# Value products moved ahead of the output projection inside an attention step, and filler products read with a stride

## The chip, the cores and the metric

The kernel runs on one core of a Trainium2 chip. The metric is the device time of one execution in microseconds, as the median of several runs. Five engines work side by side, each with an instruction stream of its own, executed in order: TensorE (PE; its weight loads are shown as PEld), VectorE (DVE), ScalarE (ACT), GpSimd (POOL) and SyncE (SP, which here only issues DMAs). They wait for each other by semaphores.

## The reference, cut to what matters

One transformer block: attention with a relative position term, then a mixture of experts. Only the attention loop is touched.

```python
q, k, v = jnp.einsum('bsx,xAnh->Abnsh', input, w)          # b = 8, s = 512, n = 16 heads of 64
a = jnp.einsum('bnqh,bnkh->bnqk', q, k) * h ** (-0.5)
a = a + relative_causal(jnp.einsum('bnqh,nvh->bnqv', q, emb) * h ** (-0.5))
a = jax.nn.softmax(jnp.where(mask, a, NEG_INF), axis=-1)   # mask: lower triangle
o = jnp.einsum('bnqk,bnkh->bqnh', a, v).reshape(b, s, n * h)
out = o @ (out_kernel * (fan_in * fan_out) ** (-0.25)) + out_bias
```

## The kernel before

The attention loop has 64 steps, one for each pair of heads of each of the 8 batch rows: j is the step, a = j mod 8 the pair, b the batch row. The loop is software pipelined. In step j TensorE computes the score tiles of pair j (eight of them: 4 query tiles of 2 heads, widest first, k = 0 to 7, lines 1116 and 1119), projects q and k of pair j + 1 (line 1077) and a tile of v (line 1099), transposes some of the probabilities of pairs j - 2 and j - 1 (line 1130), multiplies the probabilities of pair j - 2 with v (`weighted`, lines 1150, 1158 and 1162), and projects the result of pair j - 3 to the output (`project_out`, line 1170). The order of each engine is written out by hand. Line 1025 (`turn_x`), 1180 (`turn_a`), 1202, 1209 and 1223 to 1228 are small pieces that come once in a batch row.

A score tile goes PE, then VectorE (line 1590: mask, negated row maximum, copy to `srow`), then ScalarE (line 810: exponential), then POOL (line 604: division). There are two PSUM banks for score tiles, so tile k waits until VectorE has read tile k - 2.

VectorE's order in step j is tile 0, q of head 1 (line 1621), tile 1, `low_o` of pair j - 3 (line 1634), q of head 0 of pair j + 1, tiles 2 and 3, `transpose_top` of head 0 of pair j - 1 (line 1598), tiles 4 and 5, `low_k` of head 0 (line 1628), tiles 6 and 7, `transpose_top` of head 1 of pair j - 1, and `low_k` of head 1. Once in a batch row other pieces stand between these: row statistics in step a = 0, the residual (line 1658) between tiles 6 and 7 in a = 2, and the routing: `choice` (lines 1706 to 1709) behind the second `transpose_top` of a = 5, `place` and `route` (lines 1721 to 1741) behind that of a = 6. In a = 7 POOL scatters rows to DRAM.

`weighted(j)` reads the two lower query tiles' probabilities from `pt` (line 1150; ScalarE fills it) and the two upper tiles' from `top` (lines 1158 and 1162). The way to `top`: `transpose_top` transposes 32 by 32 blocks into `quads`; SP writes `quads` to DRAM (`moved`, line 343) and reads it back in another order in 4 DMAs for each head (line 350). Head 1's reads are issued behind head 0's, when the write of head 1 has landed; `weighted` waits for both heads before its first product of line 1158. The quads of pair j - 2 are transposed at the end of VectorE's step j - 1, read back during step j and used in PE's step j. SP's order in step j is the eight reads for pair j - 2, other transfers, then the two writes for pair j - 1.

PE's project_q of head 0 of the next pair, its fourth piece in a step, waits for VectorE's `low_k` of head 1 of the step before, as both use the bank `prb[0]`.

`fill_in(n)` issues n products of 128x512 whose results are not used; 24 of them stand behind the attention loop, between the last pieces of attention and the first expert.

Of the kernel before, what the change touches and what calls it, by code (L numbers as in the profile page):

```python
# [78 lines left out]
def program(nc, x_d, xt_d, wall_d, wv_d, cols_d, wo_d, bo_d, wg_d, bg_d, w1_d, w2_d, b2_d, wmod_d,  # L79
            consts_d, ktab_d, iota_d, out_d):  # L80
    ctx = ExitStack()
    with ctx:
        def sb(name, shape, dt=F32):
            return ctx.enter_context(nc.sbuf_tensor(name, shape, dt))
# [14 lines left out]
        wohi = sb("wohi", [P, PAIRS, D], F32R)  # L99
# [88 lines left out]
        scb, trb, prb, otb, opb = bank[0:2], bank[2:4], bank[4:6], bank[6], bank[7]  # L188
# [29 lines left out]
        def wait(eng, name, value):  # L218

            if value > 0:  # L220
                eng.wait_ge(s[name], value)
# [39 lines left out]
        def top_of(par, h):  # L261

            return top[:, 2 if h else par, :]
# [715 lines left out]
        def _(pe):  # L979
# [100 lines left out]
            def project_q(j, n, a, h):  # L1080

                if h == 0:
                    if j > 1:
                        pe.wait_ge(s["kl"], 2 * j)
                    if n is not None and (a == 0 or j == 5):
                        pe.wait_ge(s["hld"], 2 * (n + 1))
                else:
                    pe.wait_ge(s["ve"], 2 if j == 1 else min(j + 3, 8 * B))
                project(prb[h][:, :], a, slice(h * P, (h + 1) * P), n, "qp")
# [51 lines left out]
            def weighted(j, par, ve):  # L1141

                a = j % PAIRS
                pe.wait_ge(s["evB"], 2 * (j + 1))
                pe.wait_ge(s["ve"], ve)
                wait(pe, "ol", j)
                g, at = a // 4, a % 4 * P
                for k in range(LOW):
                    for h in range(2):
                        pe.matmul(otb[h * HD:(h + 1) * HD, k * P:LOW * P], v[:, g, k, at + h * HD:at + (h + 1) * HD],  # L1150
                                  pt[:, h, LOFF[k]:LOFF[k] + (LOW - k) * P], start=(k == 0), stop=False)
                for h in range(2):
                    pe.wait_ge(s[f"got{h}"], 64 * (j + 1))
                for k in range(QT):
                    for h in range(2):
                        blocks = top_of(par, h).rearrange("p (i n w) -> p n i w", i=4, n=NT)
                        if k <= LOW:
                            last = pe.matmul(otb[h * HD:(h + 1) * HD, LOW * P:S].rearrange("p (n i w) -> p n i w", n=2, i=4),  # L1158
                                             v[:, g, k, at + h * HD:at + (h + 1) * HD], blocks[:, k:k + 4:3, :, :],
                                             start=False, stop=False)  # L1160
                        else:
                            last = pe.matmul(otb[h * HD:(h + 1) * HD, k * P:S].rearrange("p (i w) -> p i w", i=4),
                                             v[:, g, k, at + h * HD:at + (h + 1) * HD], blocks[:, NT - 1, :, :],
                                             start=False, stop=True)
                last.then_inc(s["pv"], 1)
# [8 lines left out]
            def turn_a(b):  # L1174

                pe.wait_ge(s["x2t"], b)
                pe.wait_ge(s["wgc"], 2)
                wait(pe, "prx", b - 1)
                for q in range(QT):
                    last = pe.transpose((lastb if b == B else xtb)[:, q * P:(q + 1) * P], h2T[:, q * P:(q + 1) * P], ident)  # L1180
                last.then_inc(s["t_a"], 1)
# [9 lines left out]
            def column_sums():  # L1191

                pe.wait_ge(s["scr"], 4)
                pe.wait_ge(s["hn"], 2)
                pe.matmul(xtb[:, 0:2 * B * E], ones32, scaled, start=True, stop=True).then_inc(s["csum"], 1)

            def logits_t(b):

                pe.wait_ge(s["hn"], min(b + 2, B))
                pe.wait_ge(s["x2"], b)  # L1200
                for q in range(QT):
                    last = pe.matmul(xtb[2 * E * q:2 * E * (q + 1), 0:P], wgc[:, b - 1, :], h2T[:, q * P:(q + 1) * P],
                                     start=True, stop=True)
                last.then_inc(s["lt"], 1)
# [47 lines left out]
            def second_step(k):  # L1252

                if k == 1:
                    pe.wait_ge(s["wall2"], 16)
                    pe.wait_ge(s["vd"], 1)
                    w_table(4, PAIRS)
                if k == 2:
                    pe.wait_ge(s["bias"], 3)
                    b_table(4, PAIRS)  # L1260

            def start(j, n, m):

                for k in range(8):
                    scores(j, k)
                    if k == 4:
                        pe.wait_ge(s["whi"], 1)
                        pe.wait_ge(s["wlo"], 1)
                        pe.wait_ge(s["wlq"], 2)
                        pe.wait_ge(s["wlo_k"], 1)  # L1270
                        project_q(j + 1, n, m, 0)
                    if k == 5:
                        project_k(j + 1, n, m)
                    first_step(k)

            def step(j, par, b, a, first, last):
                after = not (last and a == PAIRS - 1)
                n, m = (b, a + 1) if a + 1 < PAIRS else (b + 1, 0)
                if first and m in range(1, 5):
                    n = None  # L1280
                if first and a == 0:
                    start(j, n, m)
                    return
                if a == 3 and not first:
                    turn_a(b)
                if a == 4 and not first:
                    logits_t(b)
                scores(j, 0)
                project_q(j, None if first and a < 5 else b, a, 1)
                scores(j, 1)  # L1290
                if first and a == 1:
                    second_step(1)
                if first and a == 3:
                    pe.wait_ge(s["whi"], 2)
                    pe.wait_ge(s["whp"], 4)
                    pe.wait_ge(s["wlo"], 2)
                    pe.wait_ge(s["wlq"], 4)
                    pe.wait_ge(s["wlo_k"], 2)
                if after:
                    project_q(j + 1, n, m, 0)  # L1300
                scores(j, 2)
                if first and a == 1:
                    second_step(2)
                if a == 6 and not first:
                    places(b)
                scores(j, 3)
                if a == 5 and not first:
                    turn_l(b)
                if j > 1:
                    transposes(j - 2, par, 1)  # L1310
                if not (last and V_OF[a][0]):
                    pe.wait_ge(s["qe"], 2 * j + 2)
                    if a == 5:
                        pe.wait_ge(s["vlo"], b + 2)
                    if first and a == 1:
                        pe.wait_ge(s["wv"], 3)
                    project_v(prb[1], *V_OF[a][1:])
                if after:
                    project_k(j + 1, n, m)
                scores(j, 4)  # L1320
                scores(j, 5)
                if a == 5 and first:
                    column_sums()
                if j > 2:
                    if first and a == 3:
                        pe.wait_ge(s["wos"], 2)
                    if a == 3 and not first:
                        pe.wait_ge(s["x2t"], b)
                    project_out(j - 3, (a - 3) % PAIRS)
                scores(j, 6)  # L1330
                scores(j, 7)
                if first and a == 1:
                    pe.wait_ge(s["misc"], 48)
                    pe.wait_ge(s["mev"], 1)
                    pe.wait_ge(s["bias"], 4)
                transposes(j - 1, 1 - par, 0)
                if a == 3 and not last:
                    turn_x(b + 1)
                if j > 1:
                    weighted(j - 2, par, 8 * ((j - 2) // 8) + 4 * ((j - 2) % 8 // 4) + 4)  # L1340

            pe.wait_ge(s["kxt"], 32)
            pe.wait_ge(s["klt"], 1)
            def fill_in(n):

                for _ in range(n):
                    pe.matmul(prb[0][:, :], wohi[:, 0, :], wohi[:, 0:4, :].rearrange("p a d -> p (a d)"),  # L1347
                              start=True, stop=True)

            batches(turn)  # L1350
# [750 lines left out]
```

## Time and profile before

| what | value |
|---|---|
| time, median of 3 runs | 850.55 us (847.45 to 851.45) |
| the profiled execution's own time | 852.73 us |
| its span | 850.9 us |
| busy: PE, DVE, ACT, POOL | 796.0, 706.5, 621.2, 585.5 us |
| mean granted clock of TensorE | 0.982 of full speed |

The span runs from the first to the last instruction; a little time lies outside of it. Busy shares are means over stages with different limits.

### The profile page before, as it was taken

The numbers are of one execution on the slowest core, as the hardware profiler recorded it, in microseconds if no ns is written. First come the engines' busy times: TensorE is split into PE (matmuls) and PEld (weight loads), VectorE is DVE, ScalarE is ACT, GpSimd is POOL, SyncE is SP. The second block draws the span as 40 slices with busy tenths as digits, with TensorE's granted clock in tenths as the row PEclk, the third lists the DMA queues.
The fourth block names the chain that finished last, engine by engine and source line by source line (L and its number), as shares of the span: only waits on it lengthen the run. The fifth ranks groups of instructions, "written<-read, shape, count | busy, mean of one in ns | idle before, by whom it ended". The sixth has DMA issues, their size and how long they took to land. (4 is left out here: it accounts for less than half of the span.)

```text
span 850.9 us, 18099 instructions
## 1 busy us (share of the span) xinstructions
PE 796.0 (94%) x5153; PEld 623.1 (73%) x5153; DVE 706.5 (83%) x2051; ACT 621.2 (73%) x1822; POOL 585.5 (69%) x863
## 2 busy tenths in 40 slices
PE   8899799989999899999999999999999999878997
PEld 5677576666677677777777777767777777656997
DVE  6798668769788989899888988898889888975575
ACT  5777576767788778877788778877887788753564
POOL 5776356676687777786778678777878765761465
PEclk9899999999999999999999999999999999999999
DMA  8266666665666565555655465555555556555781
GB/s 292 89 194 188 188 204 218 195 195 163 203 195 208 163 223 175 183 168 173 196 165 180 152 200 174 180 168 173 173 181 159 189 174 187 168 187 180 254 283 45
DMA packets 117795, 157.09 MB, mean 185 GB/s; under 512 B 13974, under 2 KB 93703, under 8 KB 117440
## 3 DMA queue, kind: packets, MB, share of 16 engines
q1 hardware_dynamic: 114336, 149.74, 56.0%
q0 software_dynamic: 3072, 5.94, 1.9%
q8 instruction: 42, 0.69, 0.3%
q14 instruction: 57, 0.47, 0.2%
q10 hardware_dynamic: 288, 0.26, 0.1%
HBM read 83.73 MB, written 74.63 MB: 186 GB/s over the span
## 5 line engine op out<-in xcount | busy, mean ns | idle before, releaser
L810 ACT ACTIVATE prob<-srow,nmax 128x512 f32<-128x512 f32 (+3 forms) x512 | 282.3, 553 | 27.5 <-DVE nmax L1590 27.2
L604 POOL TENSOR_SCALAR prob<-prob,rsum 128x512 f32<-128x512 f32 x508 | 261.7, 533 | 37.7 <-DVE rsum L1614 36.1
L1590 DVE CUSTOM_DVE_ANT_0 srow<-bank,consts 128x512 f32<-128x512 f32 (+3 forms) x512 | 235.0, 482 | 46.3 <-issue 42.6
L597 POOL TENSOR_TENSOR qlo<-qx,qhi 128x384 fp32r<-128x384 f32 x127 | 128.6, 1013 | 152.5 <-ACT qhi L777 152.4
L1598 DVE STREAM_TRANSPOSE quads<-prob 128x896 f32<-128x896 f32 x126 | 139.4, 1106 | 33.4 <-DMA moved<-quads 31.9
L777 ACT ACTIVATE qhi<-qx 128x384 fp32r<-128x384 f32 x128 | 66.4, 519 | 112.8 <-DVE qx L1621 112.6
L1119 PE MATMUL bank<-khi,qhi 128*128 128x512 f32 (+2 forms) x384 | 138.9, 362 | 8.1 <-POOL qlo L597 5.5
L1119 PE MATMUL bank<-khi,qlo 128*128 128x512 f32 (+2 forms) x384 | 130.6, 340 | 0.0
L1119 PE MATMUL bank<-klo,qhi 128*128 128x512 f32 (+2 forms) x384 | 130.5, 340 | 0.0
L1119 PEld LDWEIGHTS bank<-khi,qhi 128*128 128x128 f32 x384 | 72.8, 190 | 44.4 <-POOL qlo L597 10.0
L1621 DVE SCALAR_TENSOR_TENSOR qx<-bank,qbias,consts 128x512 f32<-128x512 f32 x128 | 95.9, 749 | 9.5 <-PE bank L1116 5.1
L1077 PE MATMUL bank<-hhi,whi 128*128 128x512 f32 x177 | 80.8, 457 | 20.3 <-DVE klo L1628 18.7
L810 ACT ACTIVATION_READ_ACCUMULATOR prob<-srow,nmax 128x1 f32 x512 | 97.3, 190 | 0.0
L1158 PE MATMUL bank<-top,v 128*64 128x256 f32 x756 | 93.6, 383 | 2.3 <-DMA top<-moved 2.3
L1628 DVE SCALAR_TENSOR_TENSOR klo<-bank,khi 64x512 fp32r<-64x512 f32 x128 | 87.8, 686 | 2.8 <-ACT kx L772 0.8
L1119 PEld LDWEIGHTS bank<-klo,qhi 128*128 128x128 f32 x384 | 73.1, 190 | 9.9
L771 ACT ACTIVATE khi<-bank 64x512 fp32r<-64x512 f32 x128 | 75.1, 587 | 5.0 <-PE bank L1077 2.5
L1119 PEld LDWEIGHTS bank<-khi,qlo 128*128 128x128 f32 x384 | 73.1, 190 | 5.4
L1077 PEld LDWEIGHTS bank<-hhi,whi 128*128 128x128 f32 x177 | 33.6, 190 | 54.9 <-DVE klo L1628 24.2
L1077 PE MATMUL bank<-hlo,whi 128*128 128x512 f32 x177 | 70.4, 398 | 0.0
L1077 PE MATMUL bank<-hhi,wlo 128*128 128x512 f32 x177 | 70.4, 397 | 0.0
L1116 PE MATMUL bank<-kx,qx 128*128 128x128 f32 x256 | 58.5, 311 | 11.9 <-DVE nmax L1590 11.7
(280 smaller groups left out, 1603.9 us busy)
## 6 DMA issues: line engine op xcount, KB each, us to landing
moved<-quads SPq DMA_DIRECT2D x126, 448.0 KB
top<-moved SPq DMA_DIRECT2D x504, 112.0 KB, 2.8
xbuf<-fill SPq DMA_DIRECT2D x32, 192.5 KB, 3.5
x<-xbuf SPq DMA_DIRECT2D x13, 385.0 KB, 5.2
raw<-in_w SPq DMA_DIRECT2D x16, 256.0 KB, 4.0
prob<-in_w SPq DMA_DIRECT2D x16, 256.0 KB, 5.0
h2T<-in_xt SPq DMA_DIRECT2D x8, 256.0 KB, 3.7
out<-row SPq DMA_DIRECT2D x8, 256.0 KB, 2.9
```

What stands on the lines that cost most here:

```text
L597: gp.tensor_tensor(qlo[:, h, :], qx[:, h, P:S], qhi[:, h, :], ALU.subtract).then_inc(s["ql"], 1)
L604: end = gp.tensor_scalar(part, part, rsum[:, par, 4 * h + q:4 * h + q + 1], 1.0, ALU.mult, ALU.mult)
L771: act.activation(khi[0:HD, h, :], source[h * HD:(h + 1) * HD, :], ACT.Copy, scale=C_QKV)
L777: act.activation(qhi[:, h, :], qx[:, h, P:S], ACT.Copy).then_inc(s["qh"], 1)
L810: act.activation(prob[:, par, h, QOFF[q]:QOFF[q] + P * (q + 1)], srow[:, k % 4, 0:P * (q + 1)], ACT.Exp, bias=nmax[:, par, k:k + 1], scale ...
L1077: last = pe.matmul(out, w[:, a, cols], h, start=(i == 0), stop=(i == 2))
L1119: last = pe.matmul(out, a[:, h, (q - 1) * P:q * P], b[:, h, 0:P * (q + 1)], start=(i == 0), stop=(i == 2))
L1158: last = pe.matmul(otb[h * HD:(h + 1) * HD, LOW * P:S].rearrange("p (n i w) -> p n i w", n=2, i=4), v[:, g, k, at + h * HD:at + (h + 1) * ...
L1590: dve.tensor_tensor_reduce(out=srow[:, k % 4, 0:w], in0=scb[k % 2][:, 0:w], in1=mask[:, S - w:S], scale=-1.0, scalar=BIG, op0=ALU.add, op1 ...
L1598: dve.transpose(quads[:, :].rearrange("p (c n w) -> p n c w", c=4, n=NT), prob[:, par, h, QOFF[LOW]:PW].rearrange("p (n c k) -> p n c k", ...
L1621: dve.scalar_tensor_tensor(qx[:, h, :], prb[h][:, :], qbias[:, h, a:a + 1], qtab, ALU.add, ALU.mult).then_inc(s["qe"], 1)
L1628: dve.scalar_tensor_tensor(klo[0:HD, h, :], source[h * HD:(h + 1) * HD, :], C_QKV, khi[0:HD, h, :], ALU.mult, ALU.subtract).then_inc(s["kl ...
```

## The change

In each step of the attention loop from the third on, `weighted(j - 2)` stands ahead of `project_out(j - 3)`, behind score tile 5, where it stood last in the step. Its arguments and waits are the same. The filler products read the same 512 elements, with every fourth element next to each other.

```diff
                 scores(j, 5)
                 if a == 5 and first:
                     column_sums()
+                if j > 1:
+                    weighted(j - 2, par, 8 * ((j - 2) // 8) + 4 * ((j - 2) % 8 // 4) + 4)
                 if j > 2:
...
                 transposes(j - 1, 1 - par, 0)
                 if a == 3 and not last:
                     turn_x(b + 1)
-                if j > 1:
-                    weighted(j - 2, par, 8 * ((j - 2) // 8) + 4 * ((j - 2) % 8 // 4) + 4)
...
-                    pe.matmul(prb[0][:, :], wohi[:, 0, :], wohi[:, 0:4, :].rearrange("p a d -> p (a d)"),
+                    pe.matmul(prb[0][:, :], wohi[:, 0, :], wohi[:, 0:4, :].rearrange("p a (k c) -> p a c k", c=4),
                               start=True, stop=True)
```

The order of VectorE, ScalarE, POOL and SP is the same in both kernels; only TensorE's differs. Of TensorE, a step in the middle of the program from its sixth score tile's last product (128x384) to the next step's first (128x512), before the change:

```order
L1119 MATMUL bank<-khi,qlo 128x384
L1170 MATMUL bank<-ohi,wohi 128x512
L1170 MATMUL bank<-olo,wohi 128x512
L1170 MATMUL bank<-ohi,wolo 128x512
L1119 MATMUL bank<-khi,qhi 128x256
L1119 MATMUL bank<-klo,qhi 128x256
L1119 MATMUL bank<-khi,qlo 128x256
L1116 MATMUL bank<-kx,qx 128x128
L1130 MATMUL bank<-consts,prob 128x128 x3
L1150 MATMUL bank<-pt,v 64x256 x2
L1158 MATMUL bank<-top,v 64x256 x6
L1119 MATMUL bank<-khi,qhi 128x512
```

Here the value products (1150, 1158) stand between a step's last score tile (1116) and the next step's first. The same stretch of TensorE after the change:

```order
L1119 MATMUL bank<-khi,qlo 128x384
L1150 MATMUL bank<-pt,v 64x256 x2
L1158 MATMUL bank<-top,v 64x256 x6
L1170 MATMUL bank<-ohi,wohi 128x512
L1170 MATMUL bank<-olo,wohi 128x512
L1170 MATMUL bank<-ohi,wolo 128x512
L1119 MATMUL bank<-khi,qhi 128x256
L1119 MATMUL bank<-klo,qhi 128x256
L1119 MATMUL bank<-khi,qlo 128x256
L1116 MATMUL bank<-kx,qx 128x128
L1130 MATMUL bank<-consts,prob 128x128 x3
L1119 MATMUL bank<-khi,qhi 128x512
```

The value products now stand between score tiles 5 and 6, and only three transposes are left between a step's last score tile and the next step's first.

## Rows read from the trace of the kernel before

**Rows 1.** Stretches: length, busy PE, PEld, DVE, ACT, POOL, PE's clock, DMA, GB/s.

```profile
408.45:419.00 10.55, 10.55 (x68) 8.29 (x67) 10.02 (x31) 8.65 (x28) 7.05 (x11) 1.00 0.56 174
462.61:477.52 14.91, 12.65 (x76) 9.59 (x75) 13.21 (x35) 9.24 (x29) 10.60 (x15) 0.89 0.41 126
```

**Rows 2.** Timeline of PE, steps a = 0 and 1: start, length, line, operation.

```profile
406.70 0.40 PE L1170 MATMUL bank<-ohi,wohi 128*128 128x512 f32 x1
...
407.40 0.28 PE L1119 MATMUL bank<-khi,qhi 128*128 128x256 f32 x1
...
407.75 0.45 PE L1116 MATMUL bank<-kx,qx 128*128 128x128 f32 x2
...
408.45 0.87 PE L1150 MATMUL bank<-pt,v 128*64 128x256 f32 x8
409.15 1.47 PE L1158 MATMUL bank<-top,v 128*64 128x256 f32 x12
...
410.77 0.50 PE L1119 MATMUL bank<-khi,qhi 128*128 128x512 f32 x1
...
411.34 0.39 PE L1119 MATMUL bank<-khi,qlo 128*128 128x512 f32 x1
...
413.93 0.39 PE L1116 MATMUL bank<-kx,qx 128*128 128x128 f32 x2
```

**Rows 3.** Timeline of DVE in the same stretch.

```profile
408.96 0.28 DVE L1590 CUSTOM_DVE_ANT_0 srow<-bank,consts 128x128 f32<-128x128 f32 x1
...
409.17 1.10 DVE L1598 STREAM_TRANSPOSE quads<-prob 128x896 f32<-128x896 f32 x1
...
410.88 0.69 DVE L1628 SCALAR_TENSOR_TENSOR klo<-bank,khi 64x512 fp32r<-64x512 f32 x1
411.86 0.69 DVE L1590 CUSTOM_DVE_ANT_0 srow<-bank,consts 128x512 f32<-128x512 f32 x1 [0.29 <-issue]
...
413.68 0.69 DVE L1634 SCALAR_TENSOR_TENSOR olo<-bank,ohi 128x512 fp32r<-128x512 f32 x1
```

**Rows 4.** The last read of these quads on SP, and its landing.

```profile
414.43 0.43 SPq L350 DMA_DIRECT2D top<-moved  x1
...
DMA to landing us min/median/max: 2.7/2.7/2.7
```

**Rows 5.** The page's DMA issues: operation, count, size, median us to landing.

```profile
top<-moved SPq DMA_DIRECT2D x504, 112.0 KB, 2.8
```

**Rows 6.** Timeline of PE: value products begin, first, fourteenth and last in the loop.

```profile
48.06 0.44 PE L1150 MATMUL bank<-pt,v 128*64 128x256 f32 x2
...
213.59 0.44 PE L1150 MATMUL bank<-pt,v 128*64 128x256 f32 x2
...
756.64 0.44 PE L1150 MATMUL bank<-pt,v 128*64 128x256 f32 x2
```

**Rows 7.** Timeline of DVE in a = 2, the residual.

```profile
429.66 0.74 DVE L1658 SCALAR_TENSOR_TENSOR h2T<-bank,modT,h2T 128x512 f32<-128x512 f32 x1
```

**Rows 8.** Timeline of DVE around the end of steps a = 5 (373) and a = 6 (477).

```profile
373.90 1.10 DVE L1598 STREAM_TRANSPOSE quads<-prob 128x896 f32<-128x896 f32 x1
...
377.36 0.69 DVE L1628 SCALAR_TENSOR_TENSOR klo<-bank,khi 64x512 fp32r<-64x512 f32 x1
...
477.85 1.10 DVE L1598 STREAM_TRANSPOSE quads<-prob 128x896 f32<-128x896 f32 x1
...
480.96 0.69 DVE L1628 SCALAR_TENSOR_TENSOR klo<-bank,khi 64x512 fp32r<-64x512 f32 x1
```

**Rows 9.** Landing of the last reads during POOL's scatter, 402.9 to 404.1 us.

```profile
DMA to landing us min/median/max: 3.6/3.6/4.1
```

**Rows 10.** Waits of DVE, 48 to 214 us: total, times, longest.

```profile
DVE quads L1598 <- DMA moved<-quads: 25.8, 10, 4.6
```

**Rows 11.** Timeline of PE behind the loop: the last pair's value products.

```profile
766.10 1.51 PE L1158 MATMUL bank<-top,v 128*64 128x256 f32 x5 [2.35 <-DMA top<-moved]
```

**Rows 12.** Groups of instructions: the filler products, busy us, mean ns.

```profile
L1347 PE MATMUL bank<-wohi 128*128 128x512 f32 x24 | 6.7, 406 | 0.0
```

## The prediction

> **What bounds the kernel now.** I read the length of a step first, then what TensorE does in it, then what feeds its value products. The value products mark the steps: the fourteenth begins at 213.59, the last in the loop at 756.64 [rows 6], so 48 steps (six batch rows) take 543.05 us, 90.5 for a batch row, 11.3 a step. The first 13 intervals, 48.06 to 213.59, take 165.5 us, 12.7 each. A plain step takes 10.55 us, and TensorE is busy for all 10.55, at full clock, with VectorE at 10.02 [rows 1]. So a plain step is bound by TensorE, without a stall, and VectorE has half a microsecond to spare. Only some steps are longer: the one from 462.61 to 477.52 takes 14.91 us, and in it TensorE is busy for 12.65 at a mean clock of 0.89 [rows 1].
>
> What matters next is when the data of the value products arrive. In step a = 0, `transpose_top` of head 1 ends at 410.27 (409.17 + 1.10) [rows 3]. The last of the eight reads is issued at 414.43 and lands 2.7 later, at 417.1 [rows 4]: 6.86 us for write, reads and issue. The next `weighted` begins at 419.00 [rows 1] and needs the data 0.70 later (408.45 to 409.15 in the step before) [rows 2]. So the data are there 2.6 us early. The reader should see that this cover is the place of `weighted` at the step's end: the round trip is 6.9 us long and nothing shows of it.
>
> **What the change moves.** No work is added in the loop; the same products stand earlier in TensorE's stream. They come earlier by what they pass: `project_out` (406.70 to 407.40) and from tile 6 to `weighted` (407.40 to 408.45) [rows 2], 1.75 us in all. Tiles 6 and 7 come later, behind `weighted`, which takes 2.32 us (408.45 to 410.77). Tile 7 is what `transpose_top` of head 1 stands behind on VectorE. So the data start later by about 2.3 us and are wanted earlier by 1.75: 4.1 us against a cover of 2.6. Two loops now close around a step.
>
> *The round trip.* From the landing on: 0.13 us until a waiting engine starts (the last product of a score tile ends at 411.73, and VectorE, idle, starts at 411.86) [rows 2, 3]; from the first product of line 1158 to the end of `weighted` 1.62 (409.15 to 410.77); `project_out` 0.70; tiles 6 and 7 until tile 7's end 0.80 (407.40 to 408.20) [rows 2]; VectorE's 0.13 of handing over, 0.21 for tile 7 (408.96 to 409.17) and 1.10 for the transpose [rows 3]; then 6.86 until the reads land. Sum 11.55. A read here landed after 2.7, and the median over all 504 is 2.8 [rows 5]; one write and one read stand on the path, so I take 7.05 for the trip and **11.75 us** for a step. That holds for every step, however fast TensorE is.
>
> *VectorE.* During the 3.4 us of `weighted`, `project_out` and tile 6 it gets no score tile, and then, with `weighted` gone from behind tile 7, the work behind tile 7 delays TensorE itself. From line 1158 on: 1.62 + 0.70 + 0.80 + 1.44 to the end of the transpose, as above; then to the end of `low_k` 1.30 (410.27 to 411.57), tile 0, q and tile 1 1.82 (411.86 to 413.68) [rows 3], 0.13 handing over, and TensorE's score tile 3, which waits for tile 1 as there are two score banks; from score tile 3 to line 1158 again 4.02. That last number is the plain step of 10.55 [rows 1] less 1.62, 0.70, 1.05 (407.40 to 408.45) and 3.16 (410.77 to 413.93, a step's start to its fourth score tile) [rows 2]. Sum 11.83. It is about as long as the round trip, and row statistics of a = 0 are in it; other steps have less. I take 11.8 for the four plain intervals of a batch row.
>
> The other four have more work on one of these loops.
> - a = 2 to 3: the residual stands between tiles 6 and 7, ahead of the transpose. It takes 0.74, 0.70 without overlap [rows 7]: 11.75 + 0.70 = 12.45.
> - a = 5 to 6: `choice` stands between the transpose, which ends at 375.00, and `low_k`, which ends at 378.05 [rows 8]: 3.05 instead of 1.30, so 11.83 + 1.75 = 13.6. Ahead of it `project_q` of head 0 waits.
> - a = 6 to 7: `place` in the same place, 2.70 (478.95 to 481.65) [rows 8]: 13.25.
> - a = 7 to 0: during the scatter the last reads land after up to 4.1 us, not 2.7 [rows 9]. That is between 0 and 1.4 more; I take half, 12.5.
>
> A batch row becomes 4 x 11.8 + 12.45 + 13.6 + 13.25 + 12.5 = 99.0 us instead of 90.5: 8.5 more, and six of them 51.
>
> **The rest.** In the first 13 intervals VectorE's transposes waited 25.8 us for a write of `quads`, in 10 waits [rows 10]. With 2.3 us more between a step's two transposes, up to 23 of these go away, while each interval still has the floor of 11.75 (153 of the 165.5 us). I take 3 less here, and 1.75 less because the first `weighted` comes earlier: -5. Behind the loop nothing moves, but its first value products already wait for the round trip: line 1158 starts at 766.10 after an idle time of 2.35 [rows 11], 8.75 behind the one before (756.64 + 0.70). In the changed order that distance is another 11.75: +3.
>
> The fillers: 24 products, 6.7 us busy [rows 12]. No row here has a product that reads single elements with a stride. From below they cost nothing more; from above I take twice their time, 6.7. The nearest row is the same product without the stride, so I lean to the lower end: +2. The Trainium skill ("SBUF — State Buffer", "Door 1: The DMA port swizzle") says that SBUF has 16-byte lines and that an access which crosses to a new line pays a penalty; here each element would lie in a line of its own. By that the dearer end would hold, and the sum would be 5 us higher; no run here shows it.
>
> Sum: +51 - 5 + 3 + 2 = +51 on the profiled 852.73, so 904; that execution is 2.2 above the median of 850.55, and on the median it is **902 us**.
>
> **Rivals.**
> 1. *Only the round trip binds.* VectorE catches up in its idle time, routing is absorbed, and a = 5, 6 and 7 keep their present length. Then a batch row gains the floor alone: 5 plain intervals of 10.55 become 11.6 to 11.75, some 4 us, six times 24, so 874 us. Against it: `low_k` stands behind the routing in VectorE's own order. Chance 0.17.
> 2. *The stalls also cost clock.* The long step of before had a mean clock of 0.89 [rows 1], one stretch at 1.2 instead of 2.4 GHz. Each such stretch costs 14.91 x 0.11 = 1.6 us; with two in each of six batch rows, 20 us more: 922. For it: routing steps stall TensorE by 1 to 2 us. Chance 0.18.
> 3. *Faster: the round trip stays hidden.* If the data were released less late than I think, so that the 2.6 us of cover last (the move of 1.75 alone fits in them), the transposes' waits of 25.8 us vanish and little comes in their place: some half of it off, 838 us. It decides at the point where a step's tile 7 and the next `weighted` lie over 8.6 us apart (1.44 + 7.05 + 0.13). Against it: by the order TensorE needs 7.4 for what lies between (the 10.55 less 1.62, 0.70 and 0.80). Chance 0.04.
> 4. *No change*, if the gains in the first two batch rows and in the waits for v offset the rest: 850. Chance 0.03.
>
> **How the numbers follow.** 0.58 for the forecast with its own range of 888 to 915. The range of 872 to 928 takes in rivals 1 and 2 and the bounds: 6.86 or 7.7 for the trip, 0 to 1.4 for the scatter, 0 to 6.7 for the fillers. It leaves out the rest, some 0.15. Faster by over 0.5% (about what a measurement of this kernel can tell from no change) 0.04, within it 0.03, slower 0.93.
>
> **What would show it.** Line 1158 should wait in most steps for `top<-moved`, in total some tens of us, where before it did so once. Line 1077 should wait more for `klo`, in a = 6 and 7 above all. Line 1119 or 1116 should wait for `nmax`. Waits of `quads` for `moved` should nearly vanish. A plain step should take 11.6 to 11.9 us, with TensorE no longer busy throughout. If the value products start without a wait, the round trip is mis-sized; if they wait but a step takes under 11.3, VectorE's part is.

## The result, and the profile after

The changed kernel took **929.46 us** (median; 929.05 to 932.25 over 8 runs) beside 850.67 (847.45 to 851.52 over 8 runs) for the kernel before on the same chip: 1.0941 times as long, 95% interval 1.0922 to 1.0961. The direction was as predicted. The loss is 79 us instead of 51, which is just outside the range (928). The profiled execution has a span of 929.1 us, a clock of 0.995 and an own time of 930.91.

The timeline of PE gives the marks that answer to [rows 6]: value products begin first, as the fourteenth, and last in the loop.

```profile
44.79 0.87 PE L1150 MATMUL bank<-pt,v 128*64 128x256 f32 x8
...
215.33 0.65 PE L1150 MATMUL bank<-pt,v 128*64 128x256 f32 x4
...
827.72 0.44 PE L1150 MATMUL bank<-pt,v 128*64 128x256 f32 x2
```

So the first 13 intervals take 170.54 us instead of 165.53, and begin 3.27 earlier: +1.7 together, where -4.75 was forecast. The 48 intervals behind them take 612.39 instead of 543.05: +69.3 instead of +51. What lies behind the last mark takes 101.4 instead of 94.3: +7.1 instead of +5. The sum is +78.2 on the span, 27 more than forecast, and 18 of these 27 come from the 48 steps.

A plain step of the changed kernel (a = 1 to 2) and the one from a = 3 to 4, as stretches (columns as in [rows 1]):

```profile
548.07:560.13 12.06, 10.91 (x69) 8.20 (x68) 9.42 (x30) 8.66 (x28) 8.90 (x14) 1.00 0.48 152
572.44:585.80 13.36, 11.69 (x81) 9.06 (x80) 10.17 (x34) 9.76 (x28) 7.02 (x12) 1.00 0.52 158
```

In the plain step TensorE is idle for 1.15 of 12.06 us, where it had no idle time before [rows 1]. No other engine is busier than 9.42 us either. So no engine fills the step, and it must be held by loops between the engines: chains of waits that start at an instruction of one step and end at the same instruction of the next. The waits of PE say at which places (total, times, longest):

```profile
PE bank L1077 <- ACT v L781: 45.5, 47, 1.5
PE bank L1158 <- DMA top<-moved: 14.8, 17, 4.0
PE bank L1119 <- DVE nmax L1590: 10.5, 47, 1.8
PE bank L1202 <- ACT hn L756: 8.6, 6, 1.4
PE bank L1116 <- DVE nmax L1590: 7.3, 17, 0.5
PE bank L1077 <- DVE klo L1628: 5.6, 8, 2.0
```

The largest is one that the prediction did not name: project_q of head 1 (line 1077, the second piece of a step, in the bank `prb[1]`) waits for ScalarE's copy of v (line 781) out of that bank. Why that copy is late is seen on ScalarE's timeline at the turn of a step:

```profile
539.84 0.59 ACT L771 ACTIVATE khi<-bank 64x512 fp32r<-64x512 f32 x1 [2.51 <-PE bank L1116]
540.33 0.26 ACT L772 ACTIVATE kx<-bank 64x128 f32<-64x128 f32 x1
540.49 0.50 ACT L810 ACTIVATE prob<-srow,nmax 128x256 f32<-128x256 f32 x1
...
540.99 0.39 ACT L810 ACTIVATE prob<-srow,nmax 128x128 f32<-128x128 f32 x1
...
541.49 0.60 ACT L781 ACTIVATE v<-bank 128x512 f32<-128x512 f32 x1
```

and on PE's in the same stretch:

```profile
539.36 0.38 PE L1116 MATMUL bank<-kx,qx 128*128 128x128 f32 x2
539.58 0.49 PE L1130 MATMUL bank<-consts,prob 128*128 128x128 f32 x3
540.23 0.47 PE L1119 MATMUL bank<-khi,qhi 128*128 128x512 f32 x1 [0.17 <-DVE nmax L1590]
...
542.14 0.50 PE L1077 MATMUL bank<-hhi,whi 128*128 128x512 f32 x1 [0.98 <-ACT v L781]
```

ScalarE's copy of k (line 771) for head 1 overwrites what the step's score tiles read, so it waits until tile 7 is done. Then come the copy of `kx`, the exponentials of tiles 6 and 7 and the copy of v, one behind the other, and only then may project_q write. This chain from tile 7 to project_q, and from there over TensorE's work to the next tile 7, is called ScalarE's loop below. From the end of tile 7 (539.36 + 0.38 = 539.74) to project_q at 542.14 are 2.4 us; between them TensorE now has three transposes and tile 0. Over the whole run line 771 is where ScalarE waits longest:

```profile
ACT khi L771 <- PE bank L1116: 141.9, 61, 4.2
```

In the kernel before, the same instruction waited hardly at all:

```profile
ACT khi L771 <- PE bank L1077: 2.5, 4, 1.1
```

### The profile page after: what moved, and what is told of

Same layout as the page of the kernel before. It is cut to its first block and busy times, and to the rows that moved or that the text cites. A ratio compares the mean times of both kernels' runs of the same rounds, so it can differ in the third digit from the quotient of the medians.

```text
span 929.1 us, 18099 instructions
## 1 busy us (share of the span) xinstructions
PE 814.7 (88%) x5153; PEld 616.9 (66%) x5153; DVE 701.5 (76%) x2051; ACT 617.4 (66%) x1822; POOL 585.2 (63%) x863
## 5 line engine op out<-in xcount | busy, mean ns | idle before, releaser
L1119 PE MATMUL bank<-khi,qhi 128*128 128x512 f32 (+2 forms) x384 | 135.0, 352 | 13.3 <-DVE nmax L1590 10.5
L1077 PE MATMUL bank<-hhi,whi 128*128 128x512 f32 x177 | 82.3, 465 | 49.9 <-ACT v L781 43.1
L1158 PE MATMUL bank<-top,v 128*64 128x256 f32 x756 | 95.3, 386 | 15.3 <-DMA top<-moved 14.8
L1158 PEld LDWEIGHTS bank<-top,v 128*64 128x64 f32 x756 | 55.7, 138 | 36.2 <-issue 21.6
```

What stands on the lines that cost most here:

```text
L1077: last = pe.matmul(out, w[:, a, cols], h, start=(i == 0), stop=(i == 2))
L1119: last = pe.matmul(out, a[:, h, (q - 1) * P:q * P], b[:, h, 0:P * (q + 1)], start=(i == 0), stop=(i == 2))
```

## The experiments

Intervals below are means over the six batch rows from the third on, between the first products of line 1158 of successive steps, in the order a = 0 to 1, 1 to 2, and so on; "a batch row" is their sum (90.5 before, 102.07 after). Ratios are to the kernel before, run beside on the same chip.

### The two halves of the change

The move alone (the fillers as before) and the fillers alone (the value products as before):

```diff
 e1
+                if j > 1:
+                    weighted(j - 2, par, 8 * ((j - 2) // 8) + 4 * ((j - 2) % 8 // 4) + 4)
                 if j > 2:
...
                     project_out(j - 3, (a - 3) % PAIRS)
...
-                if j > 1:
-                    weighted(j - 2, par, 8 * ((j - 2) // 8) + 4 * ((j - 2) % 8 // 4) + 4)
 e2
-                    pe.matmul(prb[0][:, :], wohi[:, 0, :], wohi[:, 0:4, :].rearrange("p a d -> p (a d)"),
+                    pe.matmul(prb[0][:, :], wohi[:, 0, :], wohi[:, 0:4, :].rearrange("p a (k c) -> p a c k", c=4),
```

> The changed kernel with the fillers reading without a stride, so only the value products are moved. Theory A (the move makes nearly all of the loss; the fillers cost what the profile after shows, 3.8 us from the last pair's value products to the first expert's first product): 925 us, 3 to 5 below the changed kernel. Theory B (the fillers' stride keeps other work waiting too): 915 us or less.

> The kernel before with the strided fillers alone. Theory A: a strided filler takes 0.46 us from start to start instead of 0.23, and of the 5.5 us that this makes over 24 of them some 3.8 show: 854.5 us, slower by 0.45%. Theory B (they are hidden behind other waits): 851 us.

The move alone: 923.84 us, ratio 1.0847 (1.0813 to 1.0881), a batch row 102.1. The fillers alone: 853.58, ratio 1.0025 (0.9999 to 1.0051), that is 2.1 us with an interval from 0 to 4.3. The group of the fillers in the changed kernel, against [rows 12]:

```profile
L1347 PE MATMUL bank<-wohi 128*128 128x512 f32 x24 | 12.2, 656 | 0.0
```

They are busy for 5.5 us more. The stretch from the loop's last value products to the end shows some 3 of them: it takes 100.6 us in the changed kernel and 97.4 with the move alone, 96.3 with the fillers alone and 93.6 before. By the ratios the move alone makes 72 us of the 80, so nearly all of the loss is the move's. The ratios leave 8 us for the fillers on top of the move and 2.1 for them alone; this difference was not followed up.

### Loosening one loop at a time

Four edits on the changed kernel: ScalarE's copy of v moved ahead (e3); the value products behind `project_out`, still ahead of tile 6, which gives the round trip 0.70 us more (e4); VectorE's q of head 1 behind tile 1 instead of ahead of it, so that the score bank is free earlier and VectorE's path to tile 1 is shorter (e5); the first and the third together (e6), and all three (e7).

```diff
 e3, ScalarE (line 881 and 901)
-                if j > 1 and not (last and V_OF[a - 1][0] and a > 0):
-                    wait(act, "pv", j - 2)
-                    evac_v(j + 3, prb[1], *V_OF[a - 1][1:])
...
+                    if k == 5 and j > 0 and not (last and V_OF[a][0]):
+                        wait(act, "pv", j - 1)
+                        evac_v(j + 4, prb[1], *V_OF[a][1:])
 e4, TensorE
                     project_out(j - 3, (a - 3) % PAIRS)
+                if j > 1:
+                    weighted(j - 2, par, 8 * ((j - 2) // 8) + 4 * ((j - 2) % 8 // 4) + 4)
                 scores(j, 6)
 e5, VectorE
-                    if k == 0 and before:
+                    if k == 1 and before:
                         evac_q(j, a, 1)
```

> The changed kernel, with ScalarE's copy of the v tile (line 781) moved from the next step's start, behind the last two exponentials, into this step, behind the sixth exponential, where ScalarE stands idle until the last score tile. Theory A (a step's length is set through ScalarE: the copy of k for head 1, line 771, waits for the last score tile, two exponentials and the copy of v follow it, and the projection of q for head 1 waits for that): TensorE's waits of line 1077 for v, 45.5 us, go, and a plain step falls from 12.1 to the next bound, 11.6 to 11.8: 903 to 912 us. Theory B (the round trip of the quads or VectorE's own work is the bound, as forecast): no change, 925 to 932 us.

> The changed kernel with the value products behind the output projection instead of ahead of it. Theory A (ScalarE's path): the projection lies on the path on either side of the value products, so only part of the 14.8 us that they wait for the quads goes: 915 to 928 us. Theory B (the round trip of the quads bounds most steps): the projection's 0.70 us leave the loop in each of some 60 steps: 885 to 895 us.

> The changed kernel with VectorE's q of head 1 (line 1621, 0.66 us) behind score tile 1 instead of ahead of it, so that VectorE's path to tile 1, which TensorE's fourth score tile waits for, is 0.66 shorter. ScalarE is left as it is. Theory C (two paths of nearly equal length set a plain step: ScalarE's, 12.1 us, over line 771, two exponentials and the copy of v; and VectorE's, 12.0, over the transpose, low_k, tile 0, q and tile 1; the removal of ScalarE's wait alone had changed nothing): ScalarE's remains and a plain step stays at 12.1: 918 to 929 us. Theory D (VectorE's path alone set it): a plain step falls to 11.6 to 11.8: 900 to 912.

> Both at once: ScalarE's copy of the v tile in its idle time before the last score tile, and VectorE's q of head 1 behind tile 1. Theory C: neither alone gives much, both together let a plain step fall to the next bound, the round trip of the quads, 11.6 to 11.8 us, and the waits of line 1158 for top<-moved grow from 15 to 30 us or more: 905 to 917 us. Theory D: the same as with q alone.

> The two of the run before, and the value products behind the output projection, which shortens the round trip's loop by 0.70 us. Theory C with the round trip as the third bound: a plain step falls to 11.0 to 11.4 us: 880 to 900 us. If the round trip is not the third bound, no change against the kernel with the two alone beyond the 9 us that the same shift gave by itself: 896 to 908.

| kernel | us | ratio (interval) | a batch row | plain interval 4 to 5 |
|---|---|---|---|---|
| changed | 929.46 | 1.0941 (1.0922 to 1.0961) | 102.07 | 12.18 |
| e3, v early | 932.79 | 1.0962 (1.0927 to 1.0996) | 102.63 | 12.20 |
| e4, behind project_out | 920.1 | 1.0817 (1.0783 to 1.0852) | 100.88 | 12.06 |
| e5, q late | 949.38 | 1.1205 (1.1139 to 1.1272) | 104.8 | 12.52 |
| e6, v early and q late | 942.56 | 1.1071 (1.1008 to 1.1133) | 103.48 | 12.07 |
| e7, all three | 930.94 | 1.095 (1.0895 to 1.1006) | 101.82 | 11.83 |

My theory for e3 fell: the wait for v was gone, and the time was not. The times that the theories named for e5, e6 and e7 did not come out either: the measured ones lie 20 to 26 us above the highest of them. PE's waits in e3:

```profile
PE bank L1077 <- DVE klo L1628: 27.8, 27, 2.1
PE bank L1116 <- DVE nmax L1590: 24.0, 52, 0.5
PE bank L1158 <- DMA top<-moved: 12.4, 16, 1.9
```

The step that took 12.06 takes 11.95 in e3, and now TensorE waits for VectorE's `low_k` and tile reads, from 5.6 and 7.3 to 27.8 and 24.0 us. So VectorE's loop is only 0.11 us shorter than ScalarE's in that step. (The interval 4 to 5 of e3 is 12.20 in the mean, as some of the six end with a wait for the reads.) In e4 the waits for the reads fall from 14.8 us to

```profile
PE bank L1158 <- DMA top<-moved: 4.8, 5, 1.9
```

and the time by a good 1%; the waits for v stay (45.4 us). e5 cost time, and it loosened nothing: VectorE now stands idle until tile 1 is there, so that q of head 1 and, behind it, q of head 0 come later, and TensorE's project_k waits for q of head 0, whose bank it takes. That wait lies behind project_q, on ScalarE's loop as well:

```profile
PE bank L1077 <- ACT v L781: 44.1, 45, 1.5
PE bank L1077 <- DVE qx L1621: 17.4, 57, 0.9
```

e6 and e7 have this wait, too (17.0 us each). e7 brings the plain interval down to 11.83, and loses it again from a = 5 to 6: 15.01 instead of 13.75. Two of these six intervals take 14.3 us at full clock, with a wait of line 1077 for `klo` of 2.4 us (0.4 to 0.7 in the changed kernel); the other four have a granted clock of 0.89, which is part of the stretch at 1.2 instead of 2.4 GHz, and take 15.3 to 15.4:

```profile
599.43:614.81 15.38, 12.64 (x79) 9.77 (x77) 12.80 (x36) 9.13 (x29) 11.51 (x16) 0.89 0.42 136
```

### Two more edits on top

In the changed kernel line 1202 waits 1.4 us in each of six steps for ScalarE's `hn` (table of waits above). e9 is e4 with `turn_x`, which feeds `hn`, ahead of the value products in a = 3; e12 is e7 with that and with VectorE's `low_o` behind the first transpose.

```diff
 e9, TensorE (and ScalarE's normed(b + 1) at k = 5 instead of 6)
+                if a == 3 and not last:
+                    turn_x(b + 1)
                 if j > 1:
                     weighted(j - 2, par, 8 * ((j - 2) // 8) + 4 * ((j - 2) % 8 // 4) + 4)
 e12, VectorE, beside the edits of e7 and e9
-                    if k == 1 and j > 2:
-                        low_o(j - 3)
...
+                    if k == 3 and j > 2:
+                        low_o(j - 3)
```

> The kernel with the value products behind the output projection (920.1 us), and in a = 3 the transposes of the next batch row's input ahead of the value products, with ScalarE's normalisation of them ahead of its wait for the last score tile. Theory: step 3 to 4 was 12.9 us and not 11.8 as forecast because with the value products gone from behind tile 7, the products of line 1202 come right behind those transposes and wait 1.44 us for ScalarE, where the value products had covered it; this wait goes and the step falls to 12.2, six times: 914 to 917 us. Rival (that step is bound by VectorE's residual and statistics as well): 919 to 922.

> All together on the changed kernel: value products behind the output projection, v's copy on ScalarE early, q of head 1 behind tile 1, the input's transposes early, and low_o (line 1634, 0.75 us) moved from ahead of q of head 0 to behind the first transpose, into the stretch in which VectorE gets no score tile. Theory E: the last one takes 0.75 out of VectorE's path to q, and plain steps fall from 11.8 to 11.2 to 11.5: 900 to 918 us. Rival (VectorE's path is not the bound any more once ScalarE is out of it): 925 to 930, as without the last two less 5.

e9: 921.57, ratio 1.0891 (1.083 to 1.0951); the interval 3 to 4 falls from 12.79 in e4 to 12.07, that from 2 to 3 rises from 12.41 to 12.68, and the time is no better than e4's (ratio 1.0817). e12: 930.25, ratio 1.0997 (1.0929 to 1.1065), with plain intervals of 11.7 to 12.4. The five edits together leave a batch row at 101.61; from a = 5 to 6 it takes 15.12, as in e7 with a lower clock in four of the six.

### More work on VectorE

If VectorE's path behind tile 7 closes a loop that is about as long as a step, work added there must show in the changed kernel and less before. A reduction of 64x512 stands ahead of `low_k` of head 1, 62 times, 43.1 us busy in all.

```diff
+                if h and j > 1:
+                    dve.tensor_reduce(spare[HD:P, :], source[HD:P, :], AX.X, ALU.max)
```

> The changed kernel with one more instruction on VectorE in each step from the second on, a maximum over a 64x512 bank ahead of low_k of head 1, some 0.6 us, whose result is not used. Theory E (in the changed kernel a step is one closed path through VectorE: everything from the last transpose to q of the next pair counts, in any order, so that q moved behind tile 1 gave nothing): each step gets longer by the whole instruction: 960 to 970 us. Rival (the round trip or ScalarE's path sets the step): 929 to 945.

> The same instruction in the kernel before. Theory E: there the value products stand behind tile 7 and cover VectorE's work behind it, so plain steps hide the 0.6 us; only the steps in which TensorE already waited for low_k, some two in eight, get longer: 854 to 866 us. Rival (VectorE is as close to the bound there): 880 us or more.

In the changed kernel (e10) 965.08, ratio 1.1403 (1.1343 to 1.1462), 31.9 us more on the span: three quarters of the added work show (39 us by the ratios, 1.1403 less 1.0941). In the kernel before (e11) 864.3, ratio 1.0204 (1.0145 to 1.0263), 13 us more on the span, under a third (17 by the ratio, two fifths). The wait that grows most in e10 is that of score tiles (line 1117 there is line 1116 here), from 7.3 us to

```profile
PE bank L1117 <- DVE nmax L1591: 24.2, 57, 0.5
```

The plain interval 4 to 5 becomes 12.67 instead of 12.18, 0.5 of the 0.7 us that one such reduction takes. So e10 does not say that VectorE's loop set the step: it had some 0.2 us to spare, and TensorE still waits 44.9 us for v.

### Where the loss begins

Two kernels with the value products at other places of the order before, the fillers as before: between tiles 6 and 7 (e15), and directly behind tile 7 (e16).

```diff
 e15
                 scores(j, 6)
+                if j > 1:
+                    weighted(j - 2, par, 8 * ((j - 2) // 8) + 4 * ((j - 2) % 8 // 4) + 4)
                 scores(j, 7)
 e16
                 scores(j, 6)
                 scores(j, 7)
+                if j > 1:
+                    weighted(j - 2, par, 8 * ((j - 2) // 8) + 4 * ((j - 2) % 8 // 4) + 4)
```

> The kernel before with the value products between score tiles 6 and 7: project_out and tile 6 stand ahead of them as before, only tile 7 (0.45 us) is overtaken, and the fillers are as before. Theory F (several loops through tile 7): VectorE's loop and ScalarE's loop run from tile 7 over the evictions of head 1 to the next step's tiles, and no TensorE work but three transposes stands behind tile 7, so their length is that of the changed order, 11.8 to 12.2; 912 to 925 us (the move alone took 924). Rival (the round trip binds, as it is the only loop from which project_out and tile 6 drop out): 11.75 - 0.70 - 0.35 = 10.7 us a step, 855 to 880 us, with waits for the reads in most steps.

> The kernel before with the value products directly behind score tile 7, ahead of the three transposes and of turn_x, 0.25 us earlier than before. Theory F: tile 7 is on time and the value products cover VectorE's and ScalarE's work behind it, so 846 to 856 us and a plain step of 10.5 to 10.7. Rival: any earlier place of the value products costs, through their wait for the reads: waits on line 1158 in most steps, over 865 us.

e15: 916.2, ratio 1.0825 (1.0761 to 1.089). e16: 847.6, ratio 1.0042 (1.001 to 1.0075). One score tile of 0.45 us, overtaken or not, makes some 66 us (1.0825 less 1.0042, of 850). A batch row takes 101.07 in e15 and 90.36 in e16. Some 7 us of e15 go with a lower granted clock in five of its 48 intervals: from a = 5 to 6 two take 14.9 us at 0.89 and two 16.2 to 16.3 at 0.79, beside 13.96 in the two at full clock. A plain step of e15, and PE's waits in it:

```profile
543.00:555.06 12.06, 10.68 (x69) 8.27 (x68) 9.49 (x30) 8.68 (x28) 8.82 (x14) 1.00 0.49 157
```

```profile
PE bank L1077 <- ACT v L781: 69.6, 54, 1.6
...
PE bank L1158 <- DMA top<-moved: 4.0, 1, 4.0
```

Line 1158 waits for the reads once in the whole run, behind the loop. So in e15 the round trip does not set the plain steps, and a plain step still takes 12.06 us. ScalarE's loop alone makes that up. On PE's timeline, from a tile 7 to project_q and to the next tile 7:

```profile
545.32 0.49 PE L1116 MATMUL bank<-kx,qx 128*128 128x128 f32 x2
...
548.21 0.50 PE L1077 MATMUL bank<-hhi,whi 128*128 128x512 f32 x1 [1.38 <-ACT v L781]
...
557.37 0.49 PE L1116 MATMUL bank<-kx,qx 128*128 128x128 f32 x2
```

Tile 7 ends at 545.81 and project_q begins 2.40 us later; from there to the end of the next tile 7 (557.86) are 9.65, in which TensorE never waits: 12.05 together. A plain step of e16:

```profile
503.60:514.03 10.43, 10.43 (x68) 8.38 (x68) 9.37 (x30) 8.65 (x27) 8.79 (x13) 1.00 0.56 183
```

TensorE is never idle in it. Most intervals of e16 are a little shorter than before; the one from 3 to 4 is longer (12.14 instead of 10.83), where `turn_x` now stands behind the value products and line 1202 waits 5.2 us in six steps for `hn`.

### The routing terms, and a faster kernel

e8 is the kernel before with e5's edit. In it the interval 5 to 6 came out as 11.61 instead of 13.47, for no reason that I had. In the traces VectorE's `choice` had become short, where other POOL instructions ran beside it. So e13 and e14 take POOL's two `modulate` products out of that place, in the kernel before and in the changed one.

```diff
 e13 and e14, POOL
+                if not first and a == 6:
+                    modulate(b)
...
                 divide_high(j, par, 0)
-                if not first and a == 5:
-                    modulate(b)
                 divide_low(j, par, 0)
```

> The kernel before with q of head 1 behind tile 1. There TensorE is the bound in plain steps, and its score tile 3 waits for tile 1 in 31 of the steps, 11.7 us in total. Theory C (these waits are the same VectorE path, shorter than TensorE's work in plain steps and longer in those with other work behind tile 7): they go for the most part: 840 to 847 us. Rival (the wait only moves to the next product that needs VectorE): 849 to 853.

> The kernel before, with POOL's modulate of the normalised rows (lines 561 and 564, two two-input products of 128x512, 2.5 us) issued in step a = 6 ahead of the division of head 0 instead of in a = 5. Theory G: VectorE's choice in a = 5 takes 2.2 us in place of 0.9 because these POOL operations run beside it (its line 1706 took 0.48 to 1.70 us and line 1709 0.96 to 1.54 in the kernel before, 0.57 and 0.38 where the late q of the earlier experiment had moved it beside another POOL operation). Then line 1709 falls to about 0.4 us, the interval from a = 5 to 6 falls from 13.47 to about 12, and seven of them give 838 to 844 us. Rival: the interval is VectorE's queue and not the length of choice, or place in a = 6 now slows down as much: within 4 us of the kernel before.

> The changed kernel with the same move of POOL's modulate. Theory G: the routing terms of the sum (13.6 from a = 5 to 6 by the forecast, 13.75 measured) are this slow-down for the most part; 12.3 to 12.6 without it, 918 to 923 us. Rival: 926 to 932, with the interval from a = 5 to 6 unchanged, or that from 6 to 7 longer by as much.

e8: 857.46, ratio 1.0107 (1.0062 to 1.0152), above what both theories named: the other intervals of a batch row got longer. **e13: 836.03, ratio 0.9895 (0.9852 to 0.9938), faster than both kernels.** Its interval 5 to 6 is 11.65 instead of 13.47, and a batch row is 88.5 instead of 90.5. VectorE's timeline in e13, at the place of [rows 8]:

```profile
369.57 1.10 DVE L1598 STREAM_TRANSPOSE quads<-prob 128x896 f32<-128x896 f32 x1
370.60 0.48 DVE L1706 SCALAR_TENSOR_TENSOR lgt<-lgt,consts 128x64 f32<-128x64 f32 x1
371.12 0.22 DVE L1708 TENSOR_REDUCE rsm<-lgt 128x4 f32<-128x64 f32 x1
371.37 0.30 DVE L1709 TENSOR_TENSOR oh<-lgt,rsm 128x64 bf16<-128x64 f32 x1
371.79 0.69 DVE L1628 SCALAR_TENSOR_TENSOR klo<-bank,khi 64x512 fp32r<-64x512 f32 x1
```

From the end of the transpose to the end of `low_k` are 1.81 us instead of 3.05. That is 1.24 of the 1.82 us which the interval lost. The traces show the rest. Of the six intervals before, four take 12.72 to 12.76 at full clock, and five of e13's take 11.48 to 11.51, 1.25 less:

```profile
373.24:385.99 12.75, 11.44 (x80) 8.43 (x78) 12.21 (x37) 8.92 (x29) 10.58 (x15) 1.00 0.47 146
```

```profile
457.36:468.84 11.48, 11.17 (x79) 8.42 (x77) 11.22 (x37) 8.91 (x29) 9.22 (x14) 1.00 0.52 163
```

The other two before take 14.9 (one is in [rows 1]): TensorE waits 2.26 us for `klo` there instead of 1.0, and its granted clock in them is 0.89. e13 has no such interval.

e14: 921.06, ratio 1.0902 (1.0856 to 1.0948). Its trace has 12.48 from 5 to 6 instead of 13.75 and a batch row of 100.37 instead of 102.07; the timing alone does not tell it from the changed kernel, as the intervals overlap.

## Why the prediction was wrong, by its steps

**Right: the cover.** The value products at the step's end covered what comes behind tile 7, and the change takes that cover away. e15 and e16 show it: the loss begins where tile 7 is overtaken.

**The step that failed: "I take 11.8 for the four plain intervals".** The interval 4 to 5 is 12.18, and 8 intervals of the missing 0.38 are 3.04 a batch row, of 3.07 missed (102.07 instead of 99.0). That these agree is luck: what the prediction added on top of a plain interval is 4.6 us by the forecast and 4.6 measured by offsetting errors: residual 0.65 forecast and 0.77 measured, `choice` 1.8 and 1.57, `place` 1.45 and 0.59, scatter 0.7 and 0.91, and 3 to 4, where I expected nothing, 0.71, from the wait of line 1202 for `hn`. e9 shows that last one.

Behind the 0.38 stands the sentence "Two loops now close around a step". There are three, and the third was not looked for: tile 7, ScalarE's copy of k, two exponentials, the copy of v, project_q. It is the longest: 2.40 and 9.65 us, 12.05, in e15, where nothing else makes TensorE wait in a plain step. The plain interval of e4, where the reads rarely wait, is 12.06 too. So some 0.25 of the 0.38 us are this loop, and the other 0.12 are waits for the reads: three of the six intervals 4 to 5 of the changed kernel take 12.05 to 12.09; the other three, at whose end line 1158 starts 0.14 us after its last read has landed, take 12.26 to 12.32. VectorE's loop, 11.83 by the forecast, is 11.95 where ScalarE's is out of the way and the reads do not wait (e3). As it is so close, loosening ScalarE's loop gained nothing.

**Wrong: the round trip in every step.** Line 1158 waits for it 17 times, 14.8 us together (4.0 of them behind the loop), not in most steps with tens of us. Its size was right: in the plain step shown above the trip takes 7.17 us (541.32 to 548.49; forecast 7.05), and the data are there 0.28 us early. It is a close second: by the landings, line 1158 starts within 0.16 us of its last read in 24 of 48 steps of the changed kernel, and in 4 of e4 and 2 of e15. e4 takes 10 of these 14.8 away and gains some 10 us (1.0941 less 1.0817, of 850), and e15 is without them and slow all the same. So the first rival, that only the round trip binds, is refuted too. Its own sum does not come out as written: five times 1.05 to 1.2 is 5.3 to 6 us a batch row, not 4. The second, the clock, is refuted for this change: it was 0.995 after and 0.982 before, and none of the 48 intervals has a lower one, where two had before. In e7 and e15, with the loops changed, it does cost time from a = 5 to 6; why there and not here stays open.

**The first 13 intervals.** VectorE's waits for a write of `quads` did vanish, as forecast, from 25.8 us [rows 10] to

```profile
DVE quads L1598 <- DMA moved<-quads: 4.8, 5, 1.9
```

but the floor that takes their place is higher. The 13 intervals came out 5.0 us longer, where 3 less were forecast. If the floor is that of the later steps, 13 times 0.43 (12.18 less 11.75) is 5.6 of these 8 us; the other 2.4 stay open. (The first value products came 3.27 us earlier instead of 1.75, which takes 1.5 back.)

**The end.** Line 1158 of the last pair starts 13.05 us behind the one before (828.47 to 841.52), where 11.75 was forecast and 8.75 was the distance before; it waits longer than in [rows 11]:

```profile
841.52 0.69 PE L1158 MATMUL bank<-top,v 128*64 128x256 f32 x2 [4.01 <-DMA top<-moved]
```

The fillers' 2 us fit what they cost alone (2.1, with an interval from 0 to 4.3). That they got dearer at all is as the Trainium skill ("SBUF — State Buffer", "Door 1: The DMA port swizzle") has it of accesses that cross to a new line: the 24 products are busy for 12.2 us instead of 6.7, and not all of the 5.5 us shows in the time.

**Of the signs named beforehand,** three came: TensorE is no longer busy throughout a plain step, `quads` hardly waits, and score tiles wait more for `nmax` (17.8 us in 64 waits instead of 14.3 in 34). Three did not: line 1158 waits too rarely, line 1077 waits less for `klo` (5.6 us, before 18.7) as it already waits for v earlier in the step (without that wait, in e3, it waits 27.8), and a plain step is not under 11.9.

## What to carry to other kernels

Work that stands last in a pipelined step is cover for everything that starts at the step's last product; before it is moved, list every engine that starts there (here VectorE, ScalarE and a DMA trip) and follow each to the TensorE instruction that waits for it. When several such loops have nearly one length, the step is as long as the longest, and an experiment that loosens it only shows which is next. An instruction that takes several times its usual time beside another engine's is worth a look: moving POOL's two products gave the only kernel here that is faster than the one before, by 1%.

## What the runs showed of the hardware

VectorE's small product with two inputs (line 1709, 128x64) takes 0.22 to 0.30 us in the loop in e13 and e14 and 0.96 to 1.54 in the kernel before. There it runs beside POOL's line 561 or 564, which also have two inputs. VectorE and POOL of the kernel before, at the place of [rows 8]:

```profile
375.70 1.54 DVE L1709 TENSOR_TENSOR oh<-lgt,rsm 128x64 bf16<-128x64 f32 x1
```

```profile
375.86 1.30 POOL L561 TENSOR_TENSOR row<-raw,modb 128x512 f32<-128x512 f32 x1
377.24 1.18 POOL L564 TENSOR_TENSOR row<-row,modb 128x512 f32<-128x512 f32 x1
```

Line 1709 ends at 377.24, 0.08 us behind line 561 (377.16); where it runs beside line 564 it ends 0.07 to 0.09 behind that one. The reduction between the two (line 1708, one input) takes 0.22 us in both kernels. The Trainium skill ("SBUF — State Buffer", "Who interferes with whom") says that a VectorE instruction with two inputs in SBUF and a GpSimd instruction that reads SBUF compete for one port, which the first one holds to its end. The trace agrees in when line 1709 ends; which of the two came first is not shown: by the rows line 1709 began 0.16 us ahead of line 561, and the page of the profile calls spans on POOL rough. Beside POOL's line 604, with one tensor input, line 1709 took 0.27 to 0.30 in e13, where some 0.2 us of line 604 were left.
